# Shifting partial offset sums by one pixel with TensorE matmuls instead of SBUF-to-SBUF transfers

## The edit

The four shift transfers a group, their target `zs`, and VectorE's second sum go. TensorE instead multiplies two of the three parts with 128x128 shift matrices (a new constant) and accumulates them in `OF`, 72 columns at the end of bank 6; VectorE adds the middle part in one operation. `zz` is laid out with the rows outside the three parts. The second half of `conv` and the middle third of the sampling wait for that VectorE sum, as they share the bank. The pipeline has one stage less: `zsum`, `shift` and `offs` of a group come in one step, `place`, `hats`, `bend` and `clip` later in it than before. `NX` goes from 11 to 10. The last of the nine sampling windows is multiplied in full (144 columns) instead of the 48 columns of it that are used.

```diff
-NX, NTN, NYR, NOC = 11, 3, 12, 32
+NX, NTN, NYR, NOC = 10, 3, 12, 32
...
-    for s in range(-5, NG + 3):
+    for s in range(-4, NG + 3):
         t0 = steps[s]
-        F, M, Z, N = s + 5, s + 3, s + 2, s + 1
-        if s == -5:
+        F, Z, N = s + 4, s + 2, s + 1
+        if s == -4:
...
-        if 3 <= s + 8 < NG:
-            put(t0 + 6, "load", s + 8)
+        if 3 <= s + 7 < NG:
+            put(t0 + 6, "load", s + 7)
...
+        if 0 <= Z < NG:
+            put(t0 + 4, "shift", Z)
+            put(t0 + 4, "offs", Z)
         if 0 <= F < NG:
             put(t0 + 4, "turn", F)
             put(t0 + 4, "stats", F)
...
-        if 0 <= M < NG:
-            put(t0 + 1, "zsum", M)
-            put(t0 + 4, "shift", M)
         if 0 <= Z < NG:
-            put(t0, "offs", Z)
-            put(t0, "place", Z)
-            put(t0, "hats", Z)
-            put(t0 + 4, "bend", Z)
-            put(t0 + 4, "offs_out", Z)
-            put(t0 + 5, "reach", Z)
-            put(t0 + 5, "clip", Z)
+            put(t0 + 1, "zsum", Z)
+            put(t0 + 5, "offs_out", Z)
+            put(t0 + 5, "place", Z)
+            put(t0 + 5, "hats", Z)
+            put(t0 + 6, "bend", Z)
+            put(t0 + 7, "reach", Z)
+            put(t0 + 7, "clip", Z)
...
-    zz = S("a_zz", [128, 2, 3, 4, 18])
-    zs = S("a_zs", [128, 2, 2, 4, 18])
+    zz = S("a_zz", [128, 2, 4, 3, 18])
...
+    OF = SB[:, 6, 324:396].rearrange("p (r f) -> p r f", r=4)
...
                 w.wait_ge(y_ready, 4 * (G - 1) + 2 * h + 2)
+                if h:
+
+                    w.wait_ge(on_ready, shifts)
...
+            elif o[0] == "shift":
+                G = o[1]
+                bank_free()
+                w.wait_ge(z_step, z_count[G])
+
+                w.wait_ge(on_ready, G)
+                w.wait_ge(y_ready, 2 * convs)
+                shifts += 1
+
+                for kx in (0, 2):
+                    t = e.matmul(OF[:, :, :], k["shift"][:, kx, :], zz[:, G % 2, :, kx, :], start=(kx == 0),
+                                 stop=(kx == 2))
+                t.then_inc(shifted, 1)
...
                         w.wait_ge(y_ready, 2 * convs)
+                        w.wait_ge(on_ready, shifts)
                         w.wait_ge(x1_ready, outs)
...
-                                t0, nx = (1, 2) if 3 * h + i == NWIN - 1 else (0, NU_)
-                                m = bass.AP(m.tensor, m.offset + 31 * t0,
-                                            [list(m.ap[0]), [96, 3 * m_], [31, 3 - t0], [1, nx]])
+                                m = bass.AP(m.tensor, m.offset, [list(m.ap[0]), [96, 3 * m_], [31, 3], [1, NU_]])
                                 d = SB[:, 4 * (h % 2) + q, 0:432].rearrange("p (k t x) -> p k t x", k=12, t=3)
-                                t = e.matmul(d[:, 0:3 * m_, t0:3, NU_ * i:NU_ * i + nx],
+                                t = e.matmul(d[:, 0:3 * m_, :, NU_ * i:NU_ * i + NU_],
...
-                w.wait_ge(shifted[G % 2], 64 * (G // 2 + 1))
-                w.wait_ge(z_step, z_count[G])
+                w.wait_ge(shifted, G + 1)
...
-                e.tensor_tensor(on[:, G % 2, :, :], zs[:, G % 2, 0, :, :], zz[:, G % 2, 1, :, :], ALU.add
-                                ).then_inc(on_half, 1)
-                w.wait_ge(on_half, G + 1)
-                e.tensor_tensor(on[:, G % 2, :, :], on[:, G % 2, :, :], zs[:, G % 2, 1, :, :], ALU.add
-                                ).then_inc(on_ready, 1)
+                e.tensor_tensor(on[:, G % 2, :, :], OF[:, :, :], zz[:, G % 2, :, 1, :], ALU.add).then_inc(on_ready, 1)
...
-            elif o[0] == "shift":
-                G = o[1]
-                w.wait_ge(z_step, z_count[G])
-                w.wait_ge(filled, 1)
-                w.wait_ge(on_ready, G - 1)
-                for p, n in ((0, 112), (112, 15)):
-                    e.dma_start(zs[p + 1:p + n + 1, G % 2, 0, :, :], zz[p:p + n, G % 2, 0, :, :]
-                                ).then_inc(shifted[G % 2], 16)
-                    e.dma_start(zs[p:p + n, G % 2, 1, :, :], zz[p + 1:p + n + 1, G % 2, 2, :, :]
-                                ).then_inc(shifted[G % 2], 16)
```

More of the change, by code:

```diff
@@ L74, in _ @@
             e.dma_start(k["ident"][:, :], ins["ident"][:, :]).then_inc(loaded, 16)
+            e.dma_start(k["shift"][:, :, :], ins["shift"][:, :, :]).then_inc(loaded, 16)
             e.dma_start(k["wcv"][:, :, :], ins["wcv"][:, :, :]).then_inc(loaded, 16)
@@ L77, in _ @@
             e.dma_start(k["cy"][:, :, :], ins["cy"][:, :, :]).then_inc(loaded, 16)
-            e.wait_ge(loaded, 64)
+            e.wait_ge(loaded, 80)
             e.wait_ge(w_in, 16)
@@ L270, in sem @@
         return sems[-1]
-    turned, convolved, sampled, conv_out = (
-        sem(n) for n in ("turned", "convolved", "sampled", "conv_out"))
-    shifted = [sem(f"shifted{i}") for i in range(2)]
+    turned, convolved, shifted, sampled, conv_out = (
+        sem(n) for n in ("turned", "convolved", "shifted", "sampled", "conv_out"))
     normed, y_ready, bent, taken_act = (sem(n) for n in ("normed", "y_ready", "bent", "taken_act"))
     taken_dve = sem("taken_dve")
-    on_half = sem("on_half")
     filled, bn_done, mv_ready, on_ready, reached, clipped, weighed_dve, turned_s, x1_ready = (
@@ L334, in tensor @@
         w = Once(e)
-        convs = outs = taken = 0
+        convs = shifts = outs = taken = 0
         def bank_free():
@@ L474, in vector @@
         e.memset(sx[:, :, :, :], 0.0)
-        e.memset(zs[:, :, :, :, :], 0.0)
         e.memset(tt[:, :, 2304:2306], 0.0).then_inc(filled, 1)
@@ L574, in gpsimd @@
                 q = G % GI
-                v = yr[:, 4 * G % NYR * 162:(4 * G % NYR + 4) * 162].rearrange("p (r k x f) -> p r k x f", r=4, k=3, x=3)
-                z = zz[:, G % 2, :, :, :].rearrange("p x r f -> p r x f")
+                v = yr[:, 4 * G % NYR * 162:(4 * G % NYR + 4) * 162].rearrange("p (r k f) -> p r k f", r=4, k=3)
+                z = zz[:, G % 2, :, :, :].rearrange("p r k f -> p r (k f)")
                 n = z_count[G]
@@ L1791, in program @@
             SA = lambda name, shape, dt=F32: ca.enter_context(nc.sbuf_tensor(name, shape, dt))
-            k |= {"zero": SA("zero", [128, 640]), "wof": SA("wof", [128, 162]), "wcv": SA("wcv", [128, 9, 128]),
+            k |= {"zero": SA("zero", [128, 640]), "wof": SA("wof", [128, 162]), "shift": SA("shift", [128, 3, 128]), "wcv": SA("wcv", [128, 9, 128]),
                   "cx": SA("cx", [128, 9, NI]), "cy": SA("cy", [128, 14, NJ])}
@@ L1815, in constants @@
     ident = np.eye(128, dtype=np.float32)
+    shift = np.zeros((128, 3, 128), np.float32)
+    for kx in range(3):
+        x = np.arange(max(0, 1 - kx), min(128, 129 - kx))
+        shift[x + kx - 1, kx, x] = 1.0
     x, t, i = np.arange(128)[:, None, None], np.arange(9)[None, :, None], np.arange(NI)[None, None, :]
@@ L1835, in constants @@
     rev = np.ascontiguousarray(ident[:, (128 - np.arange(128)) % 128])
-    return {"io": io, "pick": pick, "rev": rev, "ident": ident, "cx": np.ascontiguousarray(cx), "cy": np.ascontiguousarray(cy), "base": base, "far": far}
+    return {"io": io, "pick": pick, "rev": rev, "ident": ident, "shift": shift, "cx": np.ascontiguousarray(cx), "cy": np.ascontiguousarray(cy), "base": base, "far": far}
 OUTN = ["out"]
```

## The program it belongs to

```python
offset = conv3x3(x, w_off)                 # 18 channels: dy, dx of 9 taps
py, px = base_y + dy, base_x + dx
sampled = bilinear_gather(x, py, px)
return einsum("bckhw,ock->bohw", sampled, w_conv)
# ...
x = x + L0_conv(_ln_c(x))                  # this part
t = t + L0_ffn(_ln_t(t)); x = x + L1_conv(_ln_c(x)); t = t + L1_ffn(_ln_t(t))
```

## The kernel as it stood

| | |
|---|---|
| time, median of 3 | 3825.51 us (3823.72 to 3841.43) |
| the profiled execution's own time | 3841.43 us |
| its span | 3839.4 us |
| deformable convolution, first and last sampling matmul | 63.3 and 1936.8 us |
| TensorE busy over the span | 3610.1 us (94%) |
| VectorE, ScalarE, GpSimd busy | 77%, 41%, 38% |

### One profiled run, no edit

The page is one execution under the profiler, slowest core; times in us unless marked ns, Lnnn a source line. Parts: engine busy times, 40 slices in busy tenths (PEclk is TensorE's granted clock), DMA queues, the critical chain, the costliest instruction groups (busy, mean ns, idle before and its releaser), DMA issues. The chain is left out here.

```text
span 3839.4 us, 89557 instructions
## 1 busy us (share of the span) xinstructions
PE 3610.1 (94%) x30999; PEld 2413.2 (63%) x30999; DVE 2961.2 (77%) x9816; ACT 1557.2 (41%) x4565; POOL 1465.1 (38%) x2661
## 2 busy tenths in 40 slices
PE   4999999999999999999969999999999999996668
PEld 3777667777667766777645666666666666664445
DVE  4777767777677676777748999999999999996634
ACT  3444444444444444444302433443443344344234
POOL 3445444454444444545413333333333333333210
PEclk7999999999999999999979999999999999998755
DMA  5545455444554554544437777777777777885789
GB/s 107 113 105 119 106 99 107 107 114 105 103 104 103 118 104 100 107 107 104 76 120 262 275 274 275 270 277 268 269 272 281 274 273 268 286 304 162 264 317 394
DMA packets 651556, 719.00 MB, mean 187 GB/s; under 512 B 102640, under 2 KB 534128, under 8 KB 634720
## 3 DMA queue, kind: packets, MB, share of 16 engines
q1 hardware_dynamic: 545632, 639.30, 55.7%
q10 hardware_dynamic: 104448, 71.85, 6.3%
q0 software_dynamic: 1024, 2.10, 0.2%
HBM read 521.06 MB, written 181.50 MB: 183 GB/s over the span
## 5 line engine op out<-in xcount | busy, mean ns | idle before, releaser
L409 PE MATMUL a_sb<-a_sr,wcv 128*128 128x512 f32 (+3 forms) x2820 | 1053.4, 515 | 1.9 <-issue 1.1
L391 PEld LDWEIGHTS a_sb<-a_tt,a_win 32*128 32x128 f32 x19008 | 643.1, 187 | 151.2 <-issue 151.2
L391 PE MATMUL a_sb<-a_tt,a_win 32*128 32x144 f32 (+1 forms) x19008 | 661.9, 292 | 53.0 <-DMA a_win<-xtp 24.8
L409 PEld LDWEIGHTS a_sb<-a_sr,wcv 128*128 128x128 f32 x2820 | 493.6, 191 | 335.7 <-issue 290.5
L1173 DVE TENSOR_TENSOR b_P<-b_P,b_x 128x1024 f32<-128x1024 f32 x512 | 620.3, 1212 | 0.0
L468 ACT COPY a_sr<-a_sb 128x432 f32<-128x432 f32 (+14 forms) x1172 | 363.0, 389 | 435.9 <-PE a_sb L391 435.9
L496 DVE COPY a_sr<-a_sb 128x432 f32<-128x432 f32 (+14 forms) x1172 | 419.3, 413 | 153.8 <-PE a_sb L391 143.9
L1076 PE MATMUL b_z<-b_P,b_ew 128*128 128x512 f32 x1024 | 461.9, 594 | 0.0
L1079 PE MATMUL b_z<-b_P,b_ew 128*128 128x512 f32 x1024 | 460.3, 592 | 0.0
L1302 POOL TENSOR_TENSOR b_ss<-b_st 128x12 f32<-128x12 f32 (+2 forms) x139 | 30.0, 215 | 1049.8 <-DVE b_pp L1247 963.3
L423 ACT ACTIVATE a_tn<-a_sb,a_rs 128x128 f32<-128x128 f32 x512 | 192.4, 456 | 577.8 <-POOL a_rs L560 577.8
(11 more groups left out here) (186 smaller groups left out, 5284.7 us busy)
## 6 DMA issues: line engine op xcount, KB each, us to landing
b_P<-pd SPq DMA_DIRECT2D x128, 2048.0 KB, 7.6
a_win<-xtp SPq DMA_DIRECT2D x2144, 36.0 KB
a_xin<-in_x SPq DMA_DIRECT2D x128, 256.0 KB, 3.4
xtp<-a_tn ACTq DMA_DIRECT2D x128, 256.0 KB, 5.7
x1d<-a_xo SPq DMA_DIRECT2D x128, 256.0 KB, 4.6
b_x<-x1d SPq DMA_DIRECT2D x128, 256.0 KB, 7.6
x2d<-b_xa SPq DMA_DIRECT2D x128, 256.0 KB, 3.4
pw<-x3d SPq DMA_DIRECT2D x128, 256.0 KB, 6.6
```

What stands on the lines that cost most here:

```text
L391: t = e.matmul(d[:, 0:3 * m_, t0:3, NU_ * i:NU_ * i + nx], win[32 * q:32 * q + 32, half_of(Q, j) % NWH, NWIN // 3 * h + i, :], m, start=(j ...
L409: t = e.matmul(ob[:, r:r + m, :], k["wcv"][:, 3 * (2 - kr) + kx, :], rows[:, :, t_, :], start=(t_ == 0 and r == 0), stop=(t_ == 8))
```

## Expected

TensorE was taken to bound the kernel, its work back to back, about 14.7 us for each of 128 steps. The terms summed as 3825.5 + 45 + 17 - 12 - 5 = 3870 us; predicted 3868 us, range 3838 to 3898.

## On the chip

Run time went up by 1.1%.

The change makes the kernel slower: 3873.06 us (median of 4, 3870.56 to 3873.45) against 3830.8 us for the kernel before in the same comparison. The ratio is 1.0106, 95% interval 1.0079 to 1.0135.

A forecast was written before the change was run, and what follows sets the result against it.

The forecast's parts named there:

- The shift matmuls: In TensorE's queue, two added f32 matmuls a step with 72 columns: 0.35 us for each of 128 steps, 45 us.
- column-bound 0.25 us: Time of the two added f32 matmuls a step on TensorE, going by their columns alone: 0.25 us.
- load-bound 0.5 us: Time of the two added f32 matmuls a step on TensorE if the weight load bounds them: 0.5 us.
- paid in full: In the deformable convolution, work added to TensorE's back-to-back queue lengthens the time by its whole length.
- The last window: In the sampling, 48 to 144 columns: 8 ns allowed on each of 132 x 16 records, 17 us added.
- The late transfers: Transfers into a_zs removed: VectorE waited 18.1 us for them in four places; 12 us taken off the median.
- 17.9 us of the trace: TensorE's idle time behind VectorE's eviction, taken as the same events as VectorE's 18.1 us of waits for transfers.
- The mark-down: Only 12 us counted for the removed transfer waits, as the profiled execution is 16 us over the median.
- The shorter filling: At the pipeline's start, one warm-up step less may give 5 us.
- few new waits: Normalisation and copies come about 1 us later but ended some 1.5 us before the next sampling needs their banks.
- The slack of 0.4 us at the second half of the offset convolution: On TensorE, this half now waits for VectorE's sum, with about 0.4 us to spare.

## Afterwards

### Why the prediction was right, and which of its terms were off

The forecast was slower, 3868 us in 3838 to 3898; 3873.06 us was measured. The main cause is as forecast: TensorE runs the convolution's steps back to back, and the change adds work to its queue. With the two shift matmuls a step taken away, and the waits that only they need, the kernel took 3826.6 us instead of 3873.1 us, so they cost 46.5 us. With the last sampling window put back from 144 to 48 columns it took 3855.0 us, so that costs 18.1 us. Against these 64.6 us stand 20.5 us that the transfers had cost. The direction and the main terms were sound; that the total came to about 5 us from the forecast is also luck, as several errors below offset each other.

- **The shift matmuls, forecast at 0.35 us a step and 45 us.** The total was right (46.5 us) by luck: the price of a step was too low, and not every step pays it. I had put it between a column-bound 0.25 us and a load-bound 0.5 us; the trace shows 0.50 us from the shift's start to the transposes', of which these give 0.05 us back. With 36 instead of 72 columns shift and transposes still took 0.94 us and the kernel 3873.2 us, so the columns don't matter, and the 128x128 weight loads are what is left to bound it. A fixed price of 0.11 us for any record doesn't explain it either: the sampling's records, which use 32 rows each in four row strips, follow each other at 35 ns (5.02 us for 144). No run changed the weights, so the load is argued from the rows, not shown by an experiment. The load rows of the kernel after show the pace:

```profile
1063.50 0.52 PEld L374 LDWEIGHTS a_sb<-a_zz,shift 128*128 128x128 f32 x4 [0.16 <-issue]
```

  Four loads of 0.19 us each end after 0.52 us, so they start (0.52 - 0.19) / 3 = 0.11 us apart. The Trainium skill, page "TensorE: Matmul & The Clock Gate", section "LDWEIGHTS (loading the stationary operand)", gives the load as its number of weight columns divided by 1.2, in ns: 107 ns for 128 columns. The trace agrees with its 110 ns between two loads, though the profile's own duration of one is 190 ns. 0.45 us over the 122 steps with a shift would be 55 us. The total came out lower, as in 19 of them TensorE's queue alone doesn't set the length: they take 14.5 us or more without the matmuls too, and that accounts for 8 us. So "paid in full", the forecast's rule for what is added to TensorE's queue, held in 103 steps and not in all.
- **The last window, forecast at 8 ns a record and 17 us.** Right in size, though the 8 ns were an allowance and not worked out. The sampling is 5.02 us with the full window and 4.87 us with the narrow one, 0.14 to 0.15 us or 9 ns on each of 16 records. Undone in the kernel after it gave 18.1 us, done alone in the kernel before it cost 16.8 us. A group of four records in the four row strips takes 5.02 / 36 = 139 ns at 144 columns; at 48 columns it takes 139 - 140 / 4 = 104 ns, about a load's interval of 110 ns. So a third of the columns saves a quarter of the time, not two thirds. That the loads are what keeps it there is likely, but no run shows it.
- **The late transfers, forecast to give 12 us.** The direction was right, the size too small. Taking the transfers out of the kernel before gave 20.5 us, and TensorE's three gaps of 4.9 to 5.7 us behind VectorE went with them. I had read the 17.9 us of the trace correctly as one event seen twice, and marked it down because the profiled execution was 16 us above the median. The mark-down itself fits: the two profiled executions, with and without the transfers, differ by 31.4 us (3841.43 and 3810.01), the medians by 20.5 us. In another trace with the transfers (the kernel before with the last window at 144 columns, an execution at its median) one step has such a gap, not three; its steady part, less 18.1 us for the window, is 16.0 us longer than without transfers (1856.1 - 18.1 - 1822.0 us from first steady sampling to last output), against 25.0 us in the profiled execution of the kernel before. What the term lacked was the price behind a gap. The granted clock fell to 0.50 there (552 to 556 us behind the gap that ended at 551.17 us), and a step with a gap of about 5 us took 21.1 to 22.5 us where it takes 14.3 us without transfers, 6.8 to 8.3 us more. It also lacked what the transfers cost in the filling, 4.6 us in the traces.
- **The shorter filling, forecast to give 5 us.** In the traces the first steady sampling comes 15 us sooner (91.55 against 106.80 us), and in SyncE's queue the window loads no longer stand behind shift transfers that wait for GpSimd's sums (21.26 against 43.38 us). I hadn't seen that queue. 4.6 us of the 15 belong to the transfers alone (102.21 us without them). These are single traces: four others with the new order have this start at 91.1 to 94.7 us.
- **A price that the sum lacked.** The new order costs time in the steady part: the kernel after without matmuls and their waits, less 18.1 us for the window, runs 1849.3 - 18.1 = 1831.2 us from first steady sampling to last output, the kernel before without transfers 1822.0 us. These 9 us eat most of the 11 us that the filling gains beyond the transfers' share (102.21 to 91.10 us). One group's transposes and offset convolution, 0.50 + 2 x 0.55 = 1.6 us, move from the filling into this part (a step late in it takes 14.43 instead of 12.80 us). Most of the rest lies in some 20 of 125 steps, which mostly take 14.5 to 16 us where they took 14.3 to 15.3 us; elsewhere the steps differ by the window's 0.15 us alone. Part of it shows as waits of TensorE for ScalarE's copies of the offset convolution, 4.7 us in all; the rest wasn't taken apart. I had expected few new waits from this. In the medians the filling and this price nearly cancel: 46.5 + 18.1 - 20.5 = 44.1 us against 3873.1 - 3828.5 = 44.6 us measured.
- **The slack of 0.4 us at the second half of the offset convolution, which in the new order waits for VectorE's sum.** Right. In the kernel after this half keeps its pace: the idle time of its weight load is 56.6 + 18.8 = 75.4 us, and 76.4 us in the kernel where it doesn't wait for VectorE at all. With the matmuls alone taken away TensorE came 0.45 us sooner and did wait, 0.10 us a step, so the slack is about 0.35 us; removing that wait as well gave 9.0 us (3835.6 to 3826.6).

The traces close on the same account between first steady sampling and last output: 46.5 for the shift, 18.1 for the window, 9.2 for the order, less 1847.0 - 1822.0 = 25.0 for the transfers, is 48.8 us, as 1895.8 - 1847.0 is. The four terms are differences of these kernels, so this sum must close; the medians' sum above, with three terms, need not.

### What to carry to other kernels

Where an engine's queue is full from end to end, price new work by what moves its next start, count only the steps that this engine really sets, and for matmuls with few columns take the interval between weight loads, not the columns: here 36 and 72 columns with 128x128 f32 weights cost the same. A transfer whose latency is hidden nearly always can still cost by the few times when an in-order engine waits for it, and by what stands behind it in the issuing queue; look at that queue while the pipeline fills. And price a gap of TensorE by how much longer the whole step gets, not by its idle time alone: here gaps of about 5 us cost 7 to 8 us each. When one cost is removed to measure it, look at the trace for a wait that it had covered: here 9 us appeared only once the matmuls were gone.

### What the runs showed of the hardware that I had not expected

Busy time per record did not tell the cost of a form: the sampling's matmuls with 144 and 48 columns both showed 36 ns, but the narrow form saves 9 ns a record in the starts and in the time (16.8 and 18.1 us in two kernels). 128x128 f32 weight loads started 0.11 us apart, and the shift took the same with 36 and with 72 columns (0.47 and 0.50 us for four records, with the transposes behind it 0.94 us in both). The transposes (0.44 to 0.50 us for four) can't tell: at the pace of the records with 162 columns (0.55 us for four) their 128 columns alone would take 0.43 us, an estimate. And after gaps of 4.9 to 5.7 us TensorE ran at a granted clock of 0.50 for the next few us (552 to 556 us behind the gap that ended at 551.17 us), and the steps with such a gap were 1.8 to 3.0 us longer than the gap explains.
